# Second norm by Newton steps on GpSimd, routing spread over the last bodies and the first two chunks, and a DMA moved, in a one-core transformer block

## Chip, cores and metric

The kernel runs on one NeuronCore of one Trainium2 chip. The metric is device time in microseconds of one launch. Before the change the median of three runs is 356.93 us (355.28 to 359.19).

## What is computed

One transformer block with adaptive layer norm: 8 sequences of 256 tokens, width 128, all in fp32 precision. Cut to what matters:

```python
mod = (silu(c) @ wmod).reshape(8, 6, 1, 128)          # per sequence: sa, ca, ga, sb, cb, gb
ga, gb = guarded(ga), guarded(gb)                     # sign kept, size at least 0.25
h = layernorm(x) * (1 + ca) + sa
x = x + ga * attention(h)                             # 16 heads of 8 columns, softmax, output product
h = layernorm(x) * (1 + cb) + sb                      # the second norm
scores = softmax(h @ gate_w.T)                        # 8 experts
idx = top_k(scores + gate_b, 2)
cw = sum(one_hot(idx) * scores[idx])                  # routing weights
h1, h3 = h @ w1.T + b1, h @ w3.T + b3                 # every expert on every token, 256 columns each
y = swiglu(h1 * h3) @ w2.T + b2
x = x + gb * (sum(cw * y) + shared_expert(h))
```

layernorm is (x - mean) / sqrt(var + 1e-5). Every expert is computed for every token and weighted by cw, which is zero but for two.

## The kernel before

The five engines run programs of their own (PE is TensorE, DVE VectorE, ACT ScalarE, POOL GpSimd, SP the DMA queue), each in program order, and meet at semaphores. The order inside each program is written out by tables of numbers at the head of `block_kernel` (L45 to L80).

The **attention** is a pipeline of bodies, b from -2 to 7, of 16 slots each (`bodies`, `body(b, par)`); b = 2 to 5 are a loop. A body holds stages of neighbouring sequences: norm and projections of sequence b + 2, scores by query and their maxima of b + 1 (`scores_q`, L1192; `maximum`, L831), scores by key, exponentials and the attend products of b (`scores_k`, L1206; `exps`, L574; `attend`, L1220), output of b - 1 (`attendedT`, `concatT`, `output`, `residual`, L1250 and after). So the last body but one (b = 6) has no projections, and the last (b = 7) no projections and no maxima. A name that ends in `_AT` gives the slot of a body in which a piece stands. Before sequence b's scores by key, its maxima are written as rows into the query tile by small DMAs of SP (`maxima_rows`, L378): those of heads 8 to 15 in body b, those of heads 0 to 7 already in body b - 1. In body 0, SP also writes the guarded ga from columns to DRAM (L383), waits, and reads it back as broadcast rows (`gate_rows`, L385), which `residual(0)` in body 1 needs.

The **second norm and routing** work on chunks of four tiles of 128 tokens (two sequences), NC = 4. In the last body VectorE collects the variances of chunks 0 to 2 (`variances2`), ScalarE takes the root (`root2`, L593), VectorE the reciprocal and the normalised tiles (`inverse2`, `normalise2`), TensorE transposes them (`normed2T`, L1283), ScalarE scales and shifts them into a high part and a full copy (`h2_parts`, L604 and L606), VectorE takes the low part (`h2_lo`, L926), and TensorE multiplies with the gate matrix (`gate`). The routing weights come from VectorE (`logits_less_max`, `expert_scores`, `top`, `expert_weights`) with one exponential of ScalarE (`gate_exp`, L611), are transposed (`cwT_chunk`, L1304), written to DRAM and read back as broadcast rows `cwB`. Chunk 3 goes the same way inside chunk 0 of the expert part.

The **expert part** runs over chunks c = 0 to 3 and n = 0 to 8 (the shared expert and eight others). First layer: two half steps u of six matmuls (L1126 to L1128), each into one of three pairs of banks. ScalarE adds a bias (L692, L701), VectorE multiplies and clips (L1043 to L1055), ScalarE takes the sigmoid (L729), GpSimd multiplies with cwB (`expert`, L487) and with the sigmoid (`gate` of GpSimd, L496), VectorE joins (`weighted`, L1098), TensorE does the second layer two experts later (L1387, bias L1382). Chunk 0 is written out, with pieces of the last sequence and of chunk 3 beside it at half steps named by `_BY`; chunks 1 to 3 are a loop. After a chunk, `scaled` (ACT), `backT` (PE) and `finish` (L1104, DVE) give the output tile `yo`, which SP stores.

ScalarE's functions lie in tables, and an `ACT_TABLE_LOAD` stands ahead of an activation whose function the loaded table has not. The square root and the exponential need different tables; so do exponential and sigmoid.

## Time and profile before

| | |
|---|---|
| median of three runs | 356.93 us (355.28 to 359.19) |
| profiled execution, its own time | 360.72 us |
| its span, first to last instruction | 358.9 us |
| mean granted TensorE clock | 0.945 |
| busy: PE, DVE, ACT, POOL | 319.0, 291.5, 225.1, 183.2 us |
| start and bodies to -1 | to 35.7 us |
| bodies 0 to 7 | 35.7 to 199.15 us |
| chunks 0 to 3 and the last output | 199.15 to 358.9 us |

The profile is one execution. Times in it count from its first instruction. A busy share says little by itself here, since each stage has a different limit; a stage is read by what the engines wait for in it. The clock is a share of 2.4 GHz: 1.00 is 2.4 and 0.50 is 1.2 GHz.

### The profile page before, as it was taken

The page shows a single profiled execution, that of the slowest core. Times are in us where ns is not written, and L with a number is a line of the kernel's source. Part 1 is how long each engine was busy: PE and PEld are TensorE (multiplying, and loading weights), DVE is VectorE, ACT ScalarE, POOL GpSimd, SP SyncE. Part 2 cuts the span into 40 slices and gives each one's busy share as a digit, 9 for nine tenths or more (in the row PEclk, how much of TensorE's full clock was granted, in tenths as well). Part 3 has the DMA queues.
Part 4 walks back from the last instruction along what each step waited for, and adds up shares of the span by engine and source line. Part 5 has one row for each costly group of instructions (what it writes and reads, how often), then busy time and mean ns, then how long its engine had stood idle before and what let it go on. Part 6 is the DMA issues. An engine that isn't in the chain of part 4 may idle for free.

```text
span 358.9 us, 6652 instructions
## 1 busy us (share of the span) xinstructions
PE 319.0 (89%) x1932; PEld 234.4 (65%) x1932; DVE 291.5 (81%) x580; ACT 225.1 (63%) x417; POOL 183.2 (51%) x241
## 2 busy tenths in 40 slices
PE   1687896999999999999599999869999999999963
PEld 1556674777777686767377775646777777777731
DVE  6779973788888888887731899998999989998982
ACT  4625875787878878776794557554545545464541
POOL 2174657174735555479000053744677576766770
PEclk9958998999999999999786999999999999999995
DMA  6900001000000000000000041202111221222200
GB/s 187 331 13 3 5 10 54 2 2 5 4 2 5 2 2 2 2 3 5 2 2 0 8 117 59 57 15 76 46 70 64 89 58 58 72 74 64 83 29 29
DMA packets 9400, 15.35 MB, mean 43 GB/s; under 512 B 3080, under 2 KB 3600, under 8 KB 9248
## 3 DMA queue, kind: packets, MB, share of 16 engines
q1 hardware_dynamic: 9216, 14.78, 13.3%
q10 hardware_dynamic: 160, 0.28, 0.3%
q8 instruction: 11, 0.18, 0.2%
q14 instruction: 13, 0.11, 0.1%
HBM read 13.67 MB, written 1.12 MB: 41 GB/s over the span
## 4 chain that ended last, share of the span: by engine, by line
PE 66%; DVE 17%; issue 8%; ACT 3%; DMA 2%; POOLq 1%; SPq 1%; POOL 0%; DVEq 0%; ACTq 0%
PE bank L1126 10%; PE bank L1128 10%; PE bank L1127 10%; PE bank L1220 9%; PE bank L1192 7%; PE bank L1206 7%; PE bank L1387 6%; DVE M L831 3%; PE bank L1250 2%; DVE F L1098 2%; DVE F L1043 2%; DVE F L1052 1%; PE bank L1235 1%; DMA xs<-in_x 1%; DMA Qst<-mhl 1%
## 5 line engine op out<-in xcount | busy, mean ns | idle before, releaser
L831 DVE TENSOR_REDUCE M<-bank 128x2 f32<-128x512 f32 x128 | 85.5, 682 | 20.7 <-PE bank L1192 19.8
L496 POOL TENSOR_TENSOR F<-F 128x512 f32<-128x512 f32 x35 | 45.6, 1304 | 87.7 <-DVE F L1098 87.7
L574 ACT ACTIVATE F<-bank 128x512 f32<-128x512 f32 x128 | 73.9, 600 | 14.5 <-PE bank L1206 13.0
L1126 PE MATMUL bank<-Kx,w13h 128*128 (+1 forms) x144 | 69.4, 482 | 0.1
L1192 PE MATMUL bank<-Kx,Qst 128*128 128x512 f32 x128 | 59.5, 470 | 7.4 <-DVE M L831 6.6
L1206 PE MATMUL bank<-Qst,Kx 128*128 128x256 f32 x256 | 53.7, 296 | 7.4 <-ACT F L574 4.1
L692 ACT ACTIVATE F<-bank,b 128x512 f32<-128x512 f32 x36 | 24.8, 689 | 52.7 <-PE bank L1128 52.6
L1206 PEld LDWEIGHTS bank<-Qst,Kx 128*128 128x128 f32 x256 | 48.5, 198 | 13.5 <-ACT F L574 5.0
L1128 PE MATMUL bank<-Kx,w13h 128*128 (+1 forms) x144 | 56.7, 394 | 0.0
L1127 PE MATMUL bank<-Kx,w13l 128*128 (+1 forms) x144 | 56.5, 392 | 0.0
L487 POOL TENSOR_TENSOR F<-F,cwB 128x512 f32<-128x512 f32 x32 | 46.6, 1458 | 0.8 <-DMA cwB<-cw_scratch 0.8
L456 POOL TENSOR_SCALAR Kx<-stage,cols 128x256 fp32r<-128x256 f32 x96 | 45.4, 496 | 0.0
L1387 PE MATMUL bank<-F,w 128*128 128x512 f32 x72 | 39.0, 624 | 5.3 <-POOL F L496 3.5
L453 POOL TENSOR_TENSOR Qst<-stage,zcol 128x256 fp32r<-128x256 f32 x24 | 14.8, 617 | 55.7 <-DVE stage L814 43.7
L1220 PE MATMUL bank<-F,Vb 128*32 128x256 f32 x512 | 36.5, 405 | 0.3
L1192 PEld LDWEIGHTS bank<-Kx,Qst 128*128 128x128 f32 x128 | 25.3, 198 | 17.1 <-DVE M L831 9.3
L1126 PEld LDWEIGHTS bank<-Kx,w13h 128*128 128x128 f32 x144 | 27.2, 189 | 13.6 <-issue 7.9
L557 ACT ACTIVATE hiS<-bank,cols 128x512 fp32r<-128x512 f32 x32 | 23.4, 732 | 19.4 <-PE bank L1128 17.5
L1127 PEld LDWEIGHTS bank<-Kx,w13l 128*128 128x128 f32 x144 | 27.2, 189 | 12.0 <-issue 7.2
L1055 DVE TENSOR_SCALAR F<-F 128x512 f32<-128x512 f32 x36 | 32.4, 900 | 1.2
L1128 PEld LDWEIGHTS bank<-Kx,w13h 128*128 128x128 f32 x144 | 27.0, 187 | 6.1
L1043 DVE SCALAR_TENSOR_TENSOR F<-bank,b,F 128x512 f32<-128x512 f32 x36 | 26.7, 742 | 4.3 <-ACT F L692 4.2
(145 smaller groups left out, 577.7 us busy)
## 6 DMA issues: line engine op xcount, KB each, us to landing
cwB<-cw_scratch SPq DMA_DIRECT2D x32, 256.0 KB, 3.3
F<-in_w SPq DMA_DIRECT2D x1, 2304.0 KB, 9.0
Qst<-mhl SPq DMA_DIRECT2D x64, 4.0 KB
out_y<-ga_b SPq DMA_DIRECT2D x4, 256.0 KB
xs<-in_x SPq DMA_DIRECT2D x3, 256.0 KB, 4.5
w<-in_w SPq DMA_DIRECT2D x1, 576.0 KB, 9.9
ga_b<-ga_scratch SPq DMA_DIRECT2D x1, 512.0 KB, 5.5
xs<-in_x ACTq DMA_DIRECT2D x1, 256.0 KB, 4.6
```

Source lines behind the costliest of these rows:

```text
L456: last = pool.tensor_scalar(Kx[:, par, J * g + j, :], stage[:, 1, g, :].bitcast(fp32), cols[:, 3 + j:4 + j], 0.0, ALU.mult, ALU.add)
L487: pool.tensor_tensor(X[r], pg[r], cwB[:, r, :], ALU.mult).then_inc(x_ready, 1)
L496: pool.tensor_tensor(av[r], X[r], sg[r], ALU.mult).then_inc(a_ready, 1)
L574: act.activation(pt[i % PE_RING], bank[ST_BANK + i % 2][:], ACT.Exp, scale=SCALE)\
L831: dve.tensor_reduce(out=M[:, par, i % 2, 2 * (i // 2):2 * (i // 2) + 2], in_=bank[S_BANK + i % 2][:].rearrange("p (a k) -> p a k", a=2), a ...
L1126: pe.matmul(out, hi, rhi, start=True, stop=False)
L1127: pe.matmul(out, lo, rhi, start=False, stop=False)
L1128: return pe.matmul(out, hi, rlo, start=False, stop=True)
L1192: pe.matmul(bank[S_BANK + i % 2][:], Qst[par][:, g, qt * P:(qt + 1) * P], Kx[:, par, 2 * pair:2 * pair + 2, :].rearrange("p a b -> p (a b) ...
L1206: last = pe.matmul(bank[ST_BANK + h % 2][:, k * S:(k + 1) * S], Kx[:, par, h, k * P:(k + 1) * P], Qst[par][:, h // J, :], start=True, stop ...
L1220: last = pe.matmul(bank[PV_BANK][32 * j:32 * j + 32, (g % 2) * S:(g % 2 + 1) * S], V[par][:, k, h, :], pt[h % PE_RING][:, k * S:(k + 1) * ...
L1387: last = pe.matmul(bank[Y_BANK][:], w2[:, n, :], av[n % R], start=False, stop=n == NX - 1)
```

## The change

The second norm's inverse root is no longer taken by ScalarE's square root and VectorE's reciprocal. VectorE makes a first guess by an integer shift and subtraction on the bits (`halved2`, `seed2`), and GpSimd does three Newton steps of four small operations (`newton`). It is done in three parts: chunks 0 and 1 in body 6, chunk 2 in body 7, chunk 3 in chunk 0. GpSimd writes the normalised tiles of chunks 0 to 2, ScalarE those of chunk 3. Transposes and high and low parts of chunks 0 and 1 stand in body 6, their gate products, routing and transposed weights in body 7. Chunk 2 and chunk 3 are routed together in chunks 0 and 1 (EARLY is 2 instead of 3). The chunk loop is written out on every engine. SP sends the maxima's rows of body 1 ahead of the ga columns and reads ga back in body 1. The products of the other four modulation vectors move from body -1 to body 0 and the statistics of the first norm's later tiles by one slot. Some tiles lie in other places, and two memsets on GpSimd are gone.

```diff
-    VAR1_AT, STD_AT, RSTD_AT = 9, 12, 13
-    MODR_AT, MODR_OUT_AT, MOD1_AT, GUARD_AT = 1, 0, 1, 1
+    VAR1_AT, STD_AT, RSTD_AT = 10, 13, 14
+    MODR_AT, MODR_OUT_AT, MOD1_AT, GUARD_AT = 4, 5, 6, 6
     EXP_TABLE_AT = 13
...
-    X2T_AT, GATE_AT = (4, 6, 7), (8, 9, 11)
-    ROOT_AT, H2_AT, GEXP_AT = 1, (4, 6, 8), 12
...
+    X2T_AT, H2_AT, H2L_AT = (8, 11), ((9, 10), (12, 13)), (11, 14)
+    GATE_AT, LOG_AT, GEXP_AT = (0, 1), 2, 3
+    SCORE_AT, TOP_AT, WEIGHT_AT, VARB_AT = 4, (5, 8), 9, 12
+    CWT_AT, CWT_OUT_AT = 12, (13, 14)
...
+    OUT_BY, RES_BY, ST2_BY, VARC_BY, SEEDC_BY, NEWTON_BY, XN2_BY = 6, 7, (3, 8), 9, 10, (5, 6, 7), 15
...
             def body(b, par):
                 if has(b, 0):
                     maxima_rows(b, par, 1)
-                if at(b, 0):
-                    gate_rows()
+                if at(b, 1):
+                    sp.wait_ge(ga_out, DMA)
+                    sp.dma_start(ga_b[:].rearrange("p b d -> p (b d)"),
+                                 gad.rearrange("b d -> (b d)").partition_broadcast(P)).then_inc(ga_in, DMA)
                 if has(b, 1):
                     maxima_rows(b + 1, 1 - par, 0)
+                if at(b, 0):
+                    sp.wait_ge(g_chain, 5)
+                    sp.dma_start(gad.rearrange("b d -> d b"), gt[:, 0, :], allow_slow_non_contiguous=True)\
+                      .then_inc(ga_out, DMA)
...
+            def newton(part, n):
+
+                T = var_tiles[part]
+                step = 12 * part + 4 * n
+                if n == 0:
+                    pool.wait_ge(seed2_done, part + 1)
+                pool.tensor_tensor(shift1[:, T], rstd2[:, T], rstd2[:, T], ALU.mult).then_inc(newton2, 1)
+                pool.wait_ge(newton2, step + 1)
+                pool.tensor_tensor(shift1[:, T], shift1[:, T], std2[:, T], ALU.mult).then_inc(newton2, 1)
+                pool.wait_ge(newton2, step + 2)
+                pool.tensor_scalar(shift1[:, T], shift1[:, T], -0.5, 1.5, ALU.mult, ALU.add).then_inc(newton2, 1)
+                pool.wait_ge(newton2, step + 3)
+                pool.tensor_tensor(rstd2[:, T], rstd2[:, T], shift1[:, T], ALU.mult).then_inc(newton2, 1)
+                pool.wait_ge(newton2, step + 4)
...
             def body(b, par):
+                if at(b, NB - 2):
+                    for n in range(3):
+                        newton(0, n)
+                    normalise2(0)
+                    normalise2(1)
...
-            def root2(part):
-                act.wait_ge(std2_in, part + 1)
-                act.activation(std2[:, part_tiles[part]], std2[:, part_tiles[part]], ACT.Sqrt).then_inc(std2_done, 1)
...
+            def normalise2(c):
+                act.wait_ge(shift2_done, 2)
+                act.wait_ge(x2T_done, c - 1)
+                for k in range(CT):
+                    t = c * CT + k
+                    last = act.activation(xn2[c % 2][:, k * P:(k + 1) * P], xs[:, t, :], ACT.Identity,
+                                          bias=shift1[:, t:t + 1], scale=rstd2[:, t:t + 1])
+                last.then_inc(xn2_ready, 1)
...
+            def seed2(part):
+                T = var_tiles[part]
+                dve.tensor_scalar(rstd2[:, T].bitcast(mybir.dt.int32), std1[:, T].bitcast(mybir.dt.int32), -1.0, 1597463007.0,
+                                  ALU.mult, ALU.add).then_inc(seed2_done, 1)
...
             def cwT_chunk(c):
-                if c == 1:
-                    pe.wait_ge(rt_ready, NB - 1)
+                pe.wait_ge(cw_done, 1 if c < EARLY else 2)
+                if c == EARLY:
+                    pe.wait_ge(yo_ready, 1)
+                if c == EARLY + 1:
+                    pe.wait_ge(cwT_done, EARLY + 1)
...
-            chunk(0)
-            with pe.Fori(1, NC) as c:
+            for c in range(NC):
                 chunk(c)
```

Three places of the engines' orders, before and after. A row is one instruction with its line, its output, its input and what it waits for; the line numbers of the changed kernel are other ones.

**ScalarE between the last projections of body -1 and body 0.** hiS is the last high part of sequence 1, Vb its values, sigc the dummy of the table load, std the root of the later tiles, xn sequence 2's normalised tiles, F an exponential. Before:

```order
L565 ACTIVATE Vb<-bank 128x32x8 [waits v_mm,idle_zero]
L675 ACTIVATE std<-std 128x12 [waits std_in]
L557 ACTIVATE hiS<-bank,cols 128x512 [waits stage_ready,qk_mm]
L664 ACT_TABLE_LOAD
L664 ACTIVATE sigc<-zcol 128x1
L529 ACTIVATE xn<-xs,shift,rstd 128x128 [waits xnT_done,rstd_done]
L529 ACTIVATE xn<-xs,shift,rstd 128x128
L574 ACTIVATE F<-bank 128x512 [waits st_mm]
L537 ACTIVATE mhl<-bank 8x256 [waits mT_done]
L574 ACTIVATE F<-bank 128x512 [waits st_mm] x3
```

After:

```order
L608 ACTIVATE Vb<-bank 128x32x8 [waits v_mm,idle_zero]
L600 ACTIVATE hiS<-bank,cols 128x512 [waits stage_ready,qk_mm]
L714 ACT_TABLE_LOAD
L714 ACTIVATE sigc<-zcol 128x1
L725 ACT_TABLE_LOAD
L725 ACTIVATE std<-std 128x12 [waits std_in]
L572 ACTIVATE xn<-xs,shift,rstd 128x128 [waits xnT_done,rstd_done]
L572 ACTIVATE xn<-xs,shift,rstd 128x128
L617 ACT_TABLE_LOAD
L617 ACTIVATE F<-bank 128x512 [waits st_mm]
L580 ACTIVATE mhl<-bank 8x256 [waits mT_done]
L617 ACTIVATE F<-bank 128x512 [waits st_mm] x3
```

The root moved from ahead of the last hiS to behind the exponential's dummy, and three table loads stand where one stood.

**ScalarE in the last body.** mhl is a maximum's high part, std the second norm's root, gaB and Kx the full copy and high part of a chunk, sc the exponential of the routing, OT an attended group. Before:

```order
L537 ACTIVATE mhl<-bank 8x256 [waits mrow1,mT_done]
L593 ACT_TABLE_LOAD
L593 ACTIVATE std<-std 128x12 [waits std2_in]
L574 ACT_TABLE_LOAD [waits pv_mm]
L574 ACTIVATE F<-bank 128x512 [waits st_mm]
L581 ACTIVATE OT<-bank 128x256 [waits pv_mm]
L574 ACTIVATE F<-bank 128x512 [waits pv_mm,st_mm] x3
L604 ACTIVATE gaB<-bank,mod 128x256 [waits mod_rest,x2T_done]
L606 ACTIVATE Kx<-bank,mod 128x256
L604 ACTIVATE gaB<-bank,mod 128x256
L606 ACTIVATE Kx<-bank,mod 128x256
```

After:

```order
L580 ACTIVATE mhl<-bank 8x256 [waits mrow1,mT_done]
L617 ACTIVATE F<-bank 128x512 [waits pv_mm,st_mm]
L624 ACTIVATE OT<-bank 128x256 [waits pv_mm]
L617 ACTIVATE F<-bank 128x512 [waits pv_mm,st_mm] x2
L660 ACTIVATE sc<-lg 128x64 [waits lg_ready]
L617 ACTIVATE F<-bank 128x512 [waits pv_mm,st_mm] x2
L624 ACTIVATE OT<-bank 128x256 [waits otr_mm,pv_mm]
L617 ACTIVATE F<-bank 128x512 [waits pv_mm,st_mm] x5
L624 ACTIVATE OT<-bank 128x256 [waits pv_mm]
```

Root, both table loads and the parts of the chunks are gone from here; the routing's exponential stands after the fourth of the body's exponentials.

**GpSimd and ScalarE around expert 7 of chunk 0.** On GpSimd L539 is the product with the sigmoid of expert 6, L530 that with cwB of expert 7. Before (the same two operations are L496 and L487) nothing stands between them:

```order
L496 TENSOR_TENSOR F<-F 128x512 [waits w2_mm,sg_ready,yx_ready]
L487 TENSOR_TENSOR F<-F,cwB 128x512 [waits a_ready,cwB_in0,gm_ready]
L496 TENSOR_TENSOR F<-F 128x512 [waits w2_mm,sg_ready,yx_ready]
L487 TENSOR_TENSOR F<-F,cwB 128x512 [waits a_ready,cwB_in1,gm_ready]
```

After:

```order
L539 TENSOR_TENSOR F<-F 128x512 [waits w2_mm,sg_ready,yx_ready]
L470 TENSOR_TENSOR shift<-rstd 128x4
L472 TENSOR_TENSOR shift<-shift,std 128x4 [waits newton2]
L474 TENSOR_SCALAR shift<-shift 128x4 [waits newton2]
L476 TENSOR_TENSOR rstd<-rstd,shift 128x4 [waits newton2]
L482 TENSOR_TENSOR shift<-mv,rstd 128x4 [waits newton2]
L484 TENSOR_SCALAR shift<-shift 128x4 [waits shift2_done]
L530 TENSOR_TENSOR F<-F,cwB 128x512 [waits a_ready,cwB_in1,gm_ready]
```

On ScalarE L750 is the bias of expert 7's second product, L742 that of expert 8's first. After:

```order
L742 ACTIVATE F<-bank,b 128x512 [waits pg_ready,g_mm]
L776 ACTIVATE F<-F 128x512 [waits a_ready,gm_ready]
L750 ACTIVATE F<-bank,b 128x512 [waits pl_ready,l_mm]
L639 ACTIVATE hiS<-xs,shift,rstd 128x128 [waits x2T_done,shift2_done]
L639 ACTIVATE hiS<-xs,shift,rstd 128x128 x3
L742 ACTIVATE F<-bank,b 128x512 [waits pg_ready,g_mm]
L776 ACTIVATE F<-F 128x512 [waits a_ready,gm_ready]
```

Six small operations moved in between on GpSimd, and ScalarE's four tiles of chunk 3, which wait for their last, in between there.

## Rows read from the trace of the kernel before

**Rows 1.** Table by stage: from:to, us; busy us of PE, PEld, DVE, ACT, POOL; clock; DMA share, GB/s

```profile
57.40:77.70 20.30, 19.77 (x165) 14.89 (x164) 14.40 (x28) 15.17 (x31) 8.67 (x18) 0.94 0.01 2
77.70:97.00 19.30, 18.68 (x165) 14.59 (x165) 16.31 (x33) 15.68 (x33) 11.88 (x22) 1.00 0.01 3
...
154.60:171.50 16.90, 16.09 (x140) 11.62 (x139) 13.63 (x29) 11.79 (x26) 14.36 (x19) 1.00 0.01 4
171.50:199.15 27.65, 23.07 (x181) 17.50 (x179) 12.13 (x49) 19.41 (x39) 0.00 (x0) 0.75 0.00 1
199.15:242.00 42.85, 38.29 (x174) 27.19 (x171) 40.32 (x93) 27.36 (x42) 19.01 (x14) 0.98 0.20 52
242.00:277.00 35.00, 35.00 (x134) 24.99 (x133) 32.36 (x48) 17.94 (x29) 22.09 (x17) 0.97 0.20 67
```

**Rows 2.** Timeline, 41 to 58 us: start, us, engine, line, [idle before <- releaser]

```profile
41.59 0.40 SPq L383 DMA_DIRECT2D ga_scratch<-gt  x1
...
56.62 0.80 PE L1206 MATMUL bank<-Qst,Kx 128*128 128x256 f32 x2 [3.15 <-DMA Qst<-mhl]
57.35 1.94 PE L1220 MATMUL bank<-F,Vb 128*32 128x256 f32 x16
```

**Rows 3.** Timeline, 18 to 37 us

```profile
18.43 1.39 PE L1139 MATMUL bank<-siluT,F 128*128 128x8 f32 x8
...
34.02 0.33 DVE L781 SCALAR_TENSOR_TENSOR shift<-mv,rstd 128x12 f32<-128x12 f32 x1
34.14 1.28 ACT L664 ACT_TABLE_LOAD   x1
...
35.54 0.86 ACT L529 ACTIVATE xn<-xs,shift,rstd 128x128 f32<-128x128 f32 x2
...
36.31 0.58 ACT L574 ACTIVATE F<-bank 128x512 f32<-128x512 f32 x1
```

**Rows 4.** Timeline of the last body, 173 to 178 us

```profile
173.78 1.28 ACT L593 ACT_TABLE_LOAD   x1
...
176.01 1.28 ACT L574 ACT_TABLE_LOAD   x1
...
177.95 1.56 PE L1206 MATMUL bank<-Qst,Kx 128*128 128x256 f32 x4 [4.12 <-ACT F L574]
```

**Rows 5.** Timeline of the last body but one

```profile
158.57 1.86 POOL L456 TENSOR_SCALAR Kx<-stage,cols 128x256 fp32r<-128x256 f32 x4
...
163.14 0.48 PE L1192 MATMUL bank<-Kx,Qst 128*128 128x512 f32 x1
```

**Rows 6.** Groups of GpSimd and ScalarE by form: xcount | busy us, mean ns | idle before

```profile
L456 POOL TENSOR_SCALAR Kx<-stage,cols 128x256 fp32r<-128x256 f32 x96 | 45.4, 496 | 0.0
L453 POOL TENSOR_TENSOR Qst<-stage,zcol 128x256 fp32r<-128x256 f32 x24 | 14.8, 617 | 55.7 <-DVE stage L814 43.7 <-PE bank L1206 12.0
...
L427 POOL MEMSET zcol<- 128x1 f32 x1 | 0.1, 100 | 0.3 <-POOLq L1474 0.3
...
L604 ACT ACTIVATE gaB<-bank,mod 128x256 f32<-128x256 f32 x8 | 4.6, 575 | 0.3 <-PE bank L1283 0.3
```

**Rows 7.** Timeline: first and last of twelve gate products in a row, last body

```profile
188.00 0.27 PE L1126 MATMUL bank<-gwh,Kx 128*128 128x8 f32 x1
...
189.25 0.25 PE L1128 MATMUL bank<-gwl,Kx 128*128 128x8 f32 x1
```

**Rows 8.** Chain that ended last: bias matmuls of chunks 1 and 2

```profile
254.11 0.86 PE bank L1382 x2
...
288.07 0.86 PE bank L1382 x2
```

**Rows 9.** Timeline of a steady step, chunk 3

```profile
337.89 0.69 ACT L701 ACTIVATE F<-bank,b 128x512 f32<-128x512 f32 x1 [0.16 <-PE bank L1128]
...
339.53 1.30 POOL L496 TENSOR_TENSOR F<-F 128x512 f32<-128x512 f32 x1 [0.97 <-DVE F L1098]
340.14 0.69 ACT L692 ACTIVATE F<-bank,b 128x512 f32<-128x512 f32 x1 [1.57 <-PE bank L1128]
```

374 lines of the change are left out of this document (192 added, 182 removed).

## Prediction

> **What bounds the kernel now.** I read the table by stage first, then the timeline around every place where TensorE is idle, then the groups by tile, then the same places in the instruction order of both kernels. The table [rows 1] has six stages: two middle heads' bodies of the attention, the last body but one, the last body, chunk 0 and chunk 1 of the expert part. A middle body (77.70 to 97.00) takes 19.3 us at full clock with every engine between 60 and 97% busy; chunk 1 takes 35.0 us with TensorE busy throughout. Three stages are out of line. The body after the gate columns' transfer takes 20.3 us behind a wait of 3.15 us. The last body takes 27.65 us at a mean granted clock of 0.75, although it has no scores by query and VectorE is busy for 12.1 us only. Chunk 0 takes 42.85 us, 7.9 more than chunk 1, with VectorE busy for 40.3. The change works on all three; it also touches the start, which it may not have meant to.
>
> **Part A, the gate columns' transfer: -4.4 us.** The transfer goes out on SP at 41.59 [rows 2]; SP waits for its landing and then issues the broadcast, and only behind both the maxima's rows of body 1. TensorE's first scores by key of that body wait 3.15 us for those rows [rows 2]. When it starts again at 56.62 it is slow: a pair of score matmuls takes 0.80 and sixteen attend matmuls 1.94, and the body is 20.3 us long where the next is 19.3 [rows 1, 2]. I price the whole at 3.15 + 1.0 for that longer body + 0.25 for the first slow pair. In the new order the rows of body 1 go ahead, and SP waits for the columns' landing behind the second half's rows, which TensorE needs only at slot 8. From the old issue to the broadcast is about 9 us, one half body. If the columns' small packets hold up the rows queued behind them, up to 3 us come back. Range -5 to -1.5.
>
> **Part B, the start: -1.0 and +4.5 us.** The four modulation products leave body -1, where they take 1.39 us on TensorE [rows 3]; in body 0 they cost some tenths of a us again. I take -1.0 (between -1.4 and 0). Against that, three numbers of the table each went up by one slot: variances, square root, reciprocal. The load of the exponential table did not move: it stays at slot 13 and stands ahead of the square root in the code of a slot. So ScalarE now loads the exponential table, loads the square root's, takes the root, and loads the exponential table once more ahead of the first exponential. The order shows it. Before, the load at 34.14 is the only one and the first exponential starts at 36.31 [rows 3]. Now from 34.14: two loads and two small activations 3.0 us (1.28 twice, and 0.2 each, as the one between the load's end at 35.42 and the normalise at 35.54 shows), then VectorE's reciprocal and shift (0.2 + 0.33 [rows 3]) as normalise waits for them, two normalised tiles 0.86, a third load 1.28: the first exponential at about 39.9 to 40.1, 3.7 us late. VectorE waits in order at its reciprocal meanwhile and holds the maxima, so TensorE has nothing else. A gap of this length cost about 1 us of slow matmuls after it at 56.62 [rows 2]; that makes 3.7 + 0.8. Bounds: +2.6, the two loads alone, to +6.
>
> The Trainium skill, "ScalarE: Activation LUTs", section "What ACT_TABLE_LOAD costs", states about 1.28 us for the load and about 1.38 us of drain, 2.66 us for each switch. The trace has 1.28 us and the next activation right behind it in both places where one follows [rows 3, 4]. By the page's figure this part would be about 2.8 us dearer, and the kernel near 354.
>
> **Part C, the last body but one: +3.0 us.** It takes 16.9 us [rows 1] and now gets the second norm of chunks 0 and 1. GpSimd ends its copies at 160.43 [rows 5] and goes on to three Newton steps of four dependent small operations, then eight tiles. The nearest rows are 0.50 us for a scaled tile of 256 columns, 0.62 for a sum of the same size, and 0.10 for a memset of one column [rows 6]. I take 0.30 for a small operation with its wait and 0.37 for a tile of 128 columns: 3.6 + 4 x 0.37 puts chunk 0's tiles at 165.5 and chunk 1's at 167.0. TensorE's slot 8, which now waits for chunk 0's tiles, starts at 163.14 [rows 5] and will be some 1 us later anyway through VectorE's added aggregates: a stall of about 1 us. ScalarE gets eight activations of 0.575 us [rows 6], 4.6 us in all, of which the body has room for some: it is busy for 11.8 of 16.9 [rows 1], but they all sit in slots 9 to 13, where two matmul banks of lead do not cover them, so 2 us of it show. Bounds +1.5 (ScalarE's room covers all but the stall) to +6 (a small operation at 0.5).
>
> **Part D, the last body: -8.0 us.** What goes first is the wait. ScalarE switches to the square root and back, 1.28 us each, with VectorE's variances between, and TensorE waits 4.12 us [rows 4]. What goes next is the slow clock: over the 27.65 us the mean is 0.75, that is some 20.7 us of full-clock time, of which 4 are the wait [rows 1, 4]. So the body's own work is about 17 us. It loses three chunks' transposes and one chunk's gate products, twelve matmuls of which take 188.00 to 189.50, 1.5 us [rows 7], and gets eight small transposes of the routing weights. I expect 19 to 20 us: about 16 of work, and waits between the four attends and the routing chain, which runs on VectorE in dependent steps and must end by slot 12. 27.65 to 19.6 is -8.0. If the clock sinks again through half of it, as it did for a body full of 8-column matmuls, 3 to 4 us of this do not come. If it stays up and the chain is not late, it is -10.
>
> **Part E, chunks 0 and 1: 0 us.** Before, the two take 42.85 + 35.0 = 77.85 us [rows 1]. TensorE's own need: two full chunks of 33.96 (the bias matmul of one chunk to that of the next [rows 8]) less 2.2 for two second layers (0.86 each, as the bias matmul) and one back transpose that chunk 0 has not, plus what stands beside: 24 gate products and 32 transposes and output products at the 0.12 us of a small matmul [rows 7], 6.7. That makes 72.4. VectorE's need is about the same, its 72.7 us [rows 1] less some 3 us of the first routing part, which now ends earlier. So 5.4 us could come. But the new places cost waits that the old ones had not. The largest: ScalarE normalises chunk 3 behind the second product of expert 7 in chunk 0 and waits there for GpSimd's shift. In a steady step ScalarE is at that place at 338.6 (337.89 + 0.69), GpSimd ends the gate that precedes the shift at 340.83, and ScalarE's next activation would start at 340.14 [rows 9]. Six small operations later it is 342.6, four tiles of about 0.45 make 344.4: some 4 us behind, of which VectorE's own extra work hides one. I take 3.0. The Newton steps ahead of experts 5 and 6 delay the product with the weights, 0.5 each. Transposing chunk 2's weights waits for the store buffer of chunk 0, about 1 us. The exponential table still costs its two loads. With the small waits of the gates for VectorE (0.4 before, three places now) that is 5.4 or a little more, so nothing is left over. Bounds: -5 if TensorE's lead hides these, +3 if none is hidden. The chunk loop written out is priced at nothing: the loop's chunks keep their 33.96 from one to the next [rows 8], which is the matmuls' own pace, so there is no branch cost to save.
>
> **Sum.** The profiled execution took 360.72 us (span 358.9), 3.8 over the median of 356.93. -4.4 - 1.0 + 4.5 + 3.0 - 8.0 + 0 = -5.9. From 360.72 that is 354.8; I put the same difference on the median and predict **351.0 us**.
>
> **Rivals.** (1) The spread-out work hides: Part E gives -4 and the last body -10, so 345. For it: both engines need only 70 to 72 us. Against it: the order puts ScalarE's wait where nothing stands to cover it. (2) The clock: the last body has less for TensorE per us than before and the gates stand in its first two slots, so it is granted 1.2 GHz for a good half; +4, so 355. For it: the clock fell twice there before [rows 1]. Against it: the 4.12 us wait that came ahead of the first fall is gone. (3) Slower: GpSimd's small operations. There are 12 in the last body but one, 4, 4 and 6 in chunk 0, all dependent, and nearly all their extra time reaches TensorE or ScalarE. Each 0.1 us more per operation costs 1.2 + about 1.0 us. At 0.3 the gain is 5.9; at 0.57 it is gone; at 0.74, above the 0.62 of a sum of 256 columns but far below the 1.30 of one of 512 [rows 6, 9], the kernel is over 1% slower: 361 and more. Against it: a memset of one column takes 0.10. (4) The transfer is not really out of the way: the rows queued behind it land late and the wait moves to slot 8 of body 1, +3, so 354.
>
> **Chances.** My forecast 0.45 (348 to 354), rival 1 0.20, rivals 2 and 4 together 0.25, rival 3 0.07, the rest to something unseen. The range takes in rival 1's 345 and rival 2's 355 with the ends of the Newton price: 343.5 to 358.5. About 1% (353.4 and 360.5) is what a measurement of this kernel can tell from no change: faster by more 0.67, within it 0.26, slower by more 0.07.
>
> **What would show it.** Three table loads and no exponential before about 39 us in the start; no wait for the maxima's rows at 53 to 57; the last body but one near 20 us with a short wait of TensorE for GpSimd's tiles; the last body near 19.6 with a clock of at least 0.9; in chunk 0 a wait of ScalarE for GpSimd's shift of 3 to 4 us; chunks 2 and 3 unchanged at 34 us. I am wrong if the start is not later by 3 us or more, if small operations on GpSimd take over 0.5 us, or if the last body keeps a clock under 0.8.

## The result: 4% slower, where a gain of 1.7% was forecast

The changed kernel takes 372.12 us (median of 4 runs, 370.81 to 372.96); the kernel before, run beside it, takes 356.90 (355.28 to 359.19). The ratio is 1.0412, with a 95% interval of 1.0362 to 1.0463. The forecast was 351.0 (343.5 to 358.5): wrong in sign and outside its range. Ratios compare fast executions alone, and an execution more than 1.5% above the fastest of its kernel counts as slow; that leaves e13 three of its six executions, one of them unusually short, and over all six its ratio is 0.994 and not 0.988.

The profiled execution took 372.54 us, span 370.5, against a span of 358.9 before. That is 11.6 us; the medians are 15.2 apart, because the execution of before that the forecast was worked from was 3.8 above its median and this one is 0.4 above.

### The profile page after: what moved, and what is told of

The parts are those of the page before. It is cut to its first block, busy times and chain, and to the rows that moved or that the text cites. A ratio compares the mean times of both kernels' runs of the same rounds, so it can differ in the third digit from the quotient of the medians.

```text
span 370.5 us, 6427 instructions
## 1 busy us (share of the span) xinstructions
PE 322.0 (87%) x1932; PEld 234.4 (63%) x1932; DVE 286.5 (77%) x571; ACT 223.0 (60%) x417; POOL 197.4 (53%) x289
## 4 chain that ended last, share of the span: by engine, by line
PE 68%; DVE 12%; ACT 7%; issue 6%; POOL 4%; DMA 1%; POOLq 0%; DVEq 0%; ACTq 0%
PE bank L1169 11%; PE bank L1171 11%; PE bank L1170 11%; PE bank L1262 8%; PE bank L1234 7%; PE bank L1442 7%; PE bank L1248 6%; DVE M L877 2%; PE bank L1294 2%; PE bank L1279 1%; DVE F L1141 1%; DVE F L1088 1%; DMA xs<-in_x 1%; POOL Kx L460 1%; ACT F L617 1%
## 5 line engine op out<-in xcount | busy, mean ns | idle before, releaser
L617 ACT ACTIVATE F<-bank 128x512 f32<-128x512 f32 x128 | 73.6, 599 | 16.5 <-PE bank L1248 15.2
L539 POOL TENSOR_TENSOR F<-F 128x512 f32<-128x512 f32 x35 | 45.5, 1300 | 68.1 <-DVE F L1141 61.9
L1234 PE MATMUL bank<-Kx,Qst 128*128 128x512 f32 x128 | 61.1, 481 | 7.6 <-DVE M L877 6.4
L742 ACT ACTIVATE F<-bank,b 128x512 f32<-128x512 f32 x36 | 24.8, 688 | 56.1 <-PE bank L1171 56.1
L1248 PE MATMUL bank<-Qst,Kx 128*128 128x256 f32 x256 | 52.8, 292 | 4.4 <-DVE stage L860 3.4
L530 POOL TENSOR_TENSOR F<-F,cwB 128x512 f32<-128x512 f32 x32 | 45.7, 1428 | 0.2
L457 POOL TENSOR_TENSOR Qst<-stage,zcol 128x256 fp32r<-128x256 f32 x24 | 14.7, 611 | 54.1 <-DVE stage L860 42.0
L1088 DVE SCALAR_TENSOR_TENSOR F<-bank,b,F 128x512 f32<-128x512 f32 x36 | 26.8, 744 | 17.2 <-ACT F L742 16.7
L1169 PE MATMUL bank<-stage,w13h 128*128 128x512 f32 x72 | 36.3, 505 | 0.6 <-DVE F L1088 0.6
L1169 PE MATMUL bank<-Kx,w13h 128*128 128x512 f32 x72 | 34.8, 483 | 0.0
L750 ACT ACTIVATE F<-bank,b 128x512 f32<-128x512 f32 x36 | 24.7, 687 | 12.5 <-PE bank L1171 11.9
L1099 DVE TENSOR_SCALAR F<-F 128x512 f32<-128x512 f32 x36 | 30.3, 842 | 1.2
L1096 DVE SCALAR_TENSOR_TENSOR F<-bank,b,F 128x512 f32<-128x512 f32 x36 | 26.8, 743 | 5.7 <-ACT F L750 5.7
L1170 PE MATMUL bank<-stage,w13l 128*128 128x512 f32 x72 | 29.9, 415 | 0.0
L1171 PE MATMUL bank<-stage,w13h 128*128 128x512 f32 x72 | 29.8, 415 | 0.0
## 6 DMA issues: line engine op xcount, KB each, us to landing
w<-in_w SPq DMA_DIRECT2D x1, 576.0 KB, 12.3
```

Of the source, the lines that this page charges most:

```text
L530: pool.tensor_tensor(X[r], pg[r], cwB[:, r, :], ALU.mult).then_inc(x_ready, 1)
L539: pool.tensor_tensor(av[r], X[r], sg[r], ALU.mult).then_inc(a_ready, 1)
L617: act.activation(pt[i % PE_RING], bank[ST_BANK + i % 2][:], ACT.Exp, scale=SCALE)\
L1169: pe.matmul(out, hi, rhi, start=True, stop=False)
L1170: pe.matmul(out, lo, rhi, start=False, stop=False)
L1171: return pe.matmul(out, hi, rlo, start=False, stop=True)
```

## The profile after

**Where the time went.** The spans can be cut at the same TensorE instructions in every trace: the start of the fourth attend of body 1, of body 5 and of body 6, the last attend of all, and the bias matmuls of chunks 1, 2 and 3. This table holds the distances, in us, read from the timeline of TensorE. It covers the experiments too; they are told below.

```
                     start  bodies  last    last   to bias  bias     bias     rest
                            2 to 5  but one body   chunk 1  1 to 2   2 to 3
before               57.35  97.97   16.65   26.18  55.80    33.96    33.96    37.0
e9 loop written out  55.56  99.02   16.63   23.72  55.77    33.96    33.96    37.0
e8 transfer          53.79  97.39   16.63   25.93  54.86    33.96    33.94    37.0
e13 transfer again   52.53  97.41   16.63   26.80  57.37    33.96    33.96    37.0
e11 e8, modulation   53.50  97.53   16.64   25.92  54.86    33.97    33.96    37.0
after                57.08  97.39   23.82   18.54  57.67    44.43    34.32    37.3
e1 weights late      56.38  97.50   22.93   18.54  57.67    40.55    34.33    37.3
e2 root first        51.97  97.49   22.93   18.84  59.45    44.94    34.32    37.3
e3 VectorE tiles     56.73  97.43   25.40   19.19  59.47    44.21    34.32    37.3
e4 rows spread       55.81  97.41   22.89   18.82  53.52    41.17    34.32    37.3
e5 e3, GpSimd quiet  56.20  97.42   23.10   18.22  57.75    44.75    34.32    37.3
e6 one Newton step   56.06  96.96   20.65   18.85  59.50    44.94    34.32    37.3
e7 all corrections   52.09  97.41   23.04   18.59  53.56    42.40    34.32    37.3
e10 e7, exp. later   52.21  96.93   21.57   18.58  53.55    43.27    34.32    37.3
e12 e7, low half     51.81  96.94   23.11   17.04  51.82    41.37    34.32    37.3
```

The first five kernels are versions of the kernel before, the others of the changed one. A stretch whose code two kernels share still differs between executions: by 1.8 us in the fifth column (57.67 and 59.45), by 1.8 in the start of before and e9, and by 3.1 in their sort of last body (23.72 to 26.80). A difference below 2 us between two single traces shows little by itself; where several kernels share a stretch, all of their traces are used below.

Table by stage of the changed kernel, for [rows 1]: from and to, length, busy us of PE, PEld, DVE, ACT, POOL with counts, granted clock, DMA share, GB/s. The stages are the last body but one, the last body, chunk 0 up to the wait at 240, its end and the start of chunk 1, the rest up to chunk 2's bias, and chunk 2 to 3.

```profile
154.50:178.30 23.80, 18.49 (x146) 13.16 (x146) 15.47 (x40) 14.83 (x32) 21.56 (x38) 0.93 0.01 2
178.30:197.80 19.50, 17.75 (x161) 12.10 (x160) 9.41 (x40) 11.66 (x25) 4.48 (x15) 0.91 0.02 6
197.80:240.00 42.20, 37.01 (x158) 27.18 (x155) 32.32 (x61) 21.28 (x37) 22.84 (x30) 0.95 0.17 53
240.00:263.00 23.00, 22.42 (x88) 15.65 (x88) 17.83 (x34) 14.15 (x23) 9.26 (x7) 0.95 0.14 51
263.00:299.00 36.00, 29.58 (x113) 20.71 (x112) 30.04 (x49) 16.08 (x26) 19.58 (x15) 0.91 0.18 53
299.00:333.30 34.30, 34.30 (x133) 24.26 (x133) 31.73 (x47) 18.08 (x29) 22.72 (x18) 1.00 0.22 70
```

The last body has become what was forecast, 18.5 us at a clock of 0.91 where it took 26.2 at 0.75. The last body but one went from 16.65 to 23.82. The large loss is the last but one row of this table: 36 us in which TensorE is busy for 29.6.

**The start**, for [rows 2, 3]. Timelines of SP and of ScalarE:

```profile
39.70 13.91 SPq L381 DMA_DIRECT2D Qst<-mhl  x7
53.66 0.45 SPq L395 DMA_DIRECT2D ga_scratch<-gt  x1
```

```profile
32.59 1.28 ACT L714 ACT_TABLE_LOAD   x1
...
34.09 1.28 ACT L725 ACT_TABLE_LOAD   x1
35.39 0.21 ACT L725 ACTIVATE std<-std 128x12 f32<-128x12 f32 x1
36.10 0.88 ACT L572 ACTIVATE xn<-xs,shift,rstd 128x128 f32<-128x128 f32 x2 [0.50 <-DVE shift L827]
36.99 1.28 ACT L617 ACT_TABLE_LOAD   x1
38.29 0.60 ACT L617 ACTIVATE F<-bank 128x512 f32<-128x512 f32 x1
```

The rows for body 1's maxima now go out ahead of the gate columns, and TensorE no longer waits for them. The three table loads stand where the instruction order put them. The last two have an activation 0.02 us behind their end (in the kernel before it is 0.01, at 35.43 and 177.30 behind the loads of [rows 3, 4]): the drain that the Trainium skill ("ScalarE: Activation LUTs", "What ACT_TABLE_LOAD costs") adds to a load does not show here either. What the loads cost appears on TensorE:

```profile
36.91 0.47 PE L1248 MATMUL bank<-Qst,Kx 128*128 128x256 f32 x2 [3.40 <-DVE stage L860]
...
38.94 0.80 PE L1248 MATMUL bank<-Qst,Kx 128*128 128x256 f32 x2
```

**The last body but one**, for [rows 5, 6]: a group by form, then the timelines of GpSimd and TensorE.

```profile
L493 POOL TENSOR_SCALAR hiS<-xs,mv,rstd 128x128 f32<-128x128 f32 x12 | 9.4, 795 | 0.3 <-POOL rstd L476 0.2
```

```profile
159.55 0.20 POOL L470 TENSOR_TENSOR shift<-rstd 128x8 f32<-128x8 f32 x1
...
162.98 6.22 POOL L493 TENSOR_SCALAR hiS<-xs,mv,rstd 128x128 f32<-128x128 f32 x8
```

```profile
163.29 0.48 PE L1234 MATMUL bank<-Kx,Qst 128*128 128x512 f32 x1
166.16 0.66 PE L1331 MATMUL bank<-ident,hiS 128*128 128x128 f32 x4 [2.15 <-POOL hiS L493]
...
167.22 1.81 PE L1262 MATMUL bank<-F,Vb 128*32 128x256 f32 x16
```

Twelve small operations take 3.4 us, 0.29 each with its wait, as priced. The tiles take 0.78 each, priced at 0.37. TensorE waits 2.15 us at its slot 8, and the sixteen attend matmuls behind take 1.81 where 1.07 is usual.

That stall is not the same in every execution. e1, e2 and e4 run the same code in this body. There the clock is already down ahead of slot 8, and TensorE, being later, waits 0.63 to 0.80 us only. In e1:

```profile
160.91 1.94 PE L1262 MATMUL bank<-F,Vb 128*32 128x256 f32 x16
...
165.61 0.65 PE L1331 MATMUL bank<-ident,hiS 128*128 128x128 f32 x4 [0.63 <-POOL hiS L493]
```

The body takes 22.9 us in all three, and 23.82 here.

**Chunks 0 and 1**, for [rows 7, 9]: TensorE's three waits for something other than a bank, with what follows them, and a gate without a wait.

```profile
226.38 0.27 PE L1169 MATMUL bank<-gwh,Kx 128*128 128x8 f32 x1 [1.90 <-DVE Kx L967]
...
228.29 0.88 PE L1169 MATMUL bank<-stage,w13h 128*128 128x512 f32 x1
229.39 0.63 PE L1171 MATMUL bank<-stage,w13h 128*128 128x512 f32 x1
...
238.72 0.81 PE L1331 MATMUL bank<-ident,hiS 128*128 128x128 f32 x4 [3.29 <-ACT hiS L639]
...
248.07 0.17 PE L1169 MATMUL bank<-gwh,Kx 128*128 128x8 f32 x1
...
249.88 0.40 PE L1171 MATMUL bank<-stage,w13h 128*128 128x512 f32 x1
...
273.28 1.01 PE L1354 MATMUL bank<-ident,cw 128*8 128x128 f32 x4 [5.66 <-DVE ga_b L1148]
...
274.94 0.63 PE L1171 MATMUL bank<-stage,w13h 128*128 128x512 f32 x1
```

Behind each wait the next six to nine matmuls of 512 columns are slow, most at 0.63 us and started 0.43 apart, not 0.23: about 1.6 us more each time. The longest wait is for VectorE's write of the store buffer. What VectorE does ahead of it, and GpSimd at the same time:

```profile
257.00 1.21 DVE L995 TENSOR_TENSOR lg<-sc,r 128x64 f32<-128x64 f32 x1
258.25 1.22 DVE L996 TENSOR_TENSOR xn<-lg,gbb 128x64 f32<-128x64 f32 x1
...
260.88 0.22 DVE L1006 TENSOR_TENSOR xn<-xn,r 128x64 f32<-128x64 f32 x1
...
272.46 0.68 DVE L1148 TENSOR_TENSOR ga_b<-bank,xs 128x512 f32<-128x512 f32 x1
```

```profile
256.83 1.30 POOL L539 TENSOR_TENSOR F<-F 128x512 f32<-128x512 f32 x1 [3.29 <-DVE F L1141]
258.09 1.29 POOL L530 TENSOR_TENSOR F<-F,cwB 128x512 f32<-128x512 f32 x1
```

An operation of this size takes 0.22 us with GpSimd idle and 1.2 when it meets one of GpSimd's: 257.00 ends at 258.21 and 258.25 at 259.47, each within 0.1 us of the end of GpSimd's operation. VectorE is behind TensorE from 256 on, and the store buffer comes at 273.

**Later chunks**, for [rows 8]: the bias matmuls of chunks 2 and 3 in the chain that ended last.

```profile
299.00 1.05 PE bank L1437 x2
333.32 1.05 PE bank L1437 x2
```

## The experiments

All ratios are to the kernel before, run on the same chip; the changed kernel itself was at 1.0412. They were run on four chips (e1 to e4, e5 to e8, e9 to e11, e12 and e13), so times of different groups are compared by their ratios. An interval is 0.3 to 0.9% wide to either side, so the difference between two kernels is good to some 2 to 4 us; what a single stretch cost is read from the traces.

**e1: the weights' transposes moved.**

```diff
-    CWT_BY, CWT_OUT_BY = (28, 30), (28, 30)
+    CWT_BY, CWT_OUT_BY = (31, 32), (31, 32)
```

> The changed kernel with one line of numbers altered: the routing weights of chunks 2 and 3 are transposed behind the first-layer halves 31 and 32 of the expert part and not 28 and 30 (their copies on ScalarE too). Theory: TensorE's 5.66 us of waiting at 273.28 is a matter of place. The transpose stands at half 28 and needs the store buffer of chunk 0, which VectorE frees at half 27 behind thirteen routing operations; it gives away the lead of three halves that TensorE has through its banks. Moved behind it, the wait and the 1 to 2 us of slow matmuls that follow go: 372.1 less 5.5 to 7.5, so 365 to 366.5. Rival: VectorE is itself the bound of chunk 1 (it is busy for 3.9 of every 4 us from 258 to 274). Then TensorE waits as long for a bank a few halves on, and the time falls by under 2 us: 370 to 372.

Measured: 367.47 us, ratio 1.0275 (1.0205 to 1.0344), span 365.2. The 5.66 us wait is gone. In its place stand short ones for VectorE's bank (1.9 in all, 0.6 in the changed kernel) and for GpSimd's product (1.9, 0.8 there). Bias 1 to 2 falls from 44.43 to 40.55. So about 3.9 us were the place, where the theory had 5.5 to 7.5 and the rival under 2; the new waits, 2.4 us of them, are the lateness of VectorE and of GpSimd behind it, which the rival had named.

**e2: root ahead of the exponential table.**

```diff
-    VAR1_AT, STD_AT, RSTD_AT = 10, 13, 14
+    VAR1_AT, STD_AT, RSTD_AT = 9, 12, 13
```

> The changed kernel with the start's three numbers as before: variances, square root and reciprocal of the first norm in slots 9, 12 and 13 of the first body, ahead of the load of the exponential table at slot 13. Theory: the two added table loads and the late first exponential cost 3.5 us net of what the moved modulation gives, so 372.1 less 3 to 4: 368 to 369. Rival: the start's gap was covered, since the fourth attend of body 1 comes within 0.4 us of where it was before; then the gate columns' move gave nothing either, and the time stays at 371.5 to 372.5.

Measured: 367.35, ratio 1.0271 (1.0211 to 1.0330). ScalarE's timeline:

```profile
31.74 1.28 ACT L714 ACT_TABLE_LOAD   x1
...
33.14 0.86 ACT L572 ACTIVATE xn<-xs,shift,rstd 128x128 f32<-128x128 f32 x2
33.91 0.57 ACT L617 ACTIVATE F<-bank 128x512 f32<-128x512 f32 x1
```

The first exponential is at 33.91 and not 38.29, and the start 5.1 us shorter; the rival, that the gap was covered, falls. Over all traces of the changed kernel with the root behind the exponential's dummy (57.08, 56.38, 56.73, 55.81, 56.20, 56.06) and with it ahead (51.97, 52.09, 52.21, 51.81) the difference of the means is 4.4 us; with e11's 53.50, the same start on the kernel before, it is 4.1.

**e3: VectorE makes the eight tiles,** in slots 7 and 8; GpSimd's two calls go.

```diff
                     for n in range(3):
                         newton(0, n)
-                    normalise2(0)
-                    normalise2(1)
...
+                    if at(b, NB - 2) and i in XN2_AT:
+                        normalise2(XN2_AT.index(i))
```

> The changed kernel with the eight normalised tiles of chunks 0 and 1 made by VectorE, in slots 7 and 8 of the last body but one, and not by GpSimd; the Newton steps stay on GpSimd. Theory: GpSimd takes 0.78 us for each tile of 128x128 with two operands by token, so TensorE waits 2.15 us at 166.16 and then runs slow. On VectorE four tiles take about 1.2 us and start at 163.0, so the wait falls to 0.5 or less, and the slow attend behind it goes: 372.1 less 2 to 3.5, so 368.5 to 370. Rival: the Newton chain (3.4 us) is what is late, and VectorE's maxima are held behind it instead: no gain, 371.5 to 373.

Measured: 374.37, ratio 1.0450 (1.0381 to 1.0518), above the changed kernel's 1.0412 and not apart from it within the intervals. The theory's gain did not come. VectorE and TensorE:

```profile
163.32 3.45 DVE L969 TENSOR_SCALAR hiS<-xs,mv,rstd 128x128 f32<-128x128 f32 x4
```

```profile
166.83 0.76 PE L1341 MATMUL bank<-ident,hiS 128*128 128x128 f32 x4 [3.13 <-DVE hiS L969]
```

A tile takes 0.86 us on VectorE while GpSimd splits weights beside it.

**e4: chunk 3's steps and both gates moved, on top of e1.**

```diff
-    OUT_BY, RES_BY, ST2_BY, VARC_BY, SEEDC_BY, NEWTON_BY, XN2_BY = 6, 7, (3, 8), 9, 10, (5, 6, 7), 15
-    X2T_BY, H2_BY, H2L_BY = (9, 16), ((9, 10), (16, 17)), (11, 18)
-    GATE_BY, LOG_BY, GEXP_BY = (13, 20), (14, 20), 21
-    SCORE_BY, TOP_BY, WEIGHT_BY = 22, (23, 25), 26
+    OUT_BY, RES_BY, ST2_BY, VARC_BY, SEEDC_BY, NEWTON_BY, XN2_BY = 6, 7, (3, 8), 9, 10, (5, 6, 7), 17
+    X2T_BY, H2_BY, H2L_BY = (9, 19), ((9, 10), (19, 20)), (11, 21)
+    GATE_BY, LOG_BY, GEXP_BY = (15, 23), (15, 23), 23
+    SCORE_BY, TOP_BY, WEIGHT_BY = 24, (25, 27), 28
```

> As the first of these runs, and besides chunk 3's normalise on ScalarE at half 17 and not 15, its transposes at 19, its gate at 23, the gate of chunk 2 at 15 and not 13, the routing at 24, 25, 27 and 28. Theory: all three long waits of TensorE in chunks 0 and 1 (1.90 for the low half of the gate's operand, 3.29 for ScalarE's wait for GpSimd's shift, 5.66 for the store buffer) come from where a step stands and not from the engines' load; each is followed by 1 to 2 us of slow matmuls. All go: 372.1 less 11 to 14, so 358 to 361, with the expert part of chunks 0 and 1 at about 90 us where it is 101.2. Rival: VectorE has no room, the waits turn up as waits for its banks: 364 to 368.

Measured: 364.42, ratio 1.0204 (1.0134 to 1.0274), span 361.2. The two waits of 1.90 and 3.29 are gone; the gate of chunk 3 now waits 1.45 for its low half. Last attend to chunk 2's bias: 94.7 us, 102.1 in the changed kernel, 89.8 before. The theory had 11 to 14 for it; 7.4 came, and the time lies where the rival had put it (364 to 368). Its waits for VectorE's banks are there, 1.5 us of them. So the places explain the two waits, and not all of the loss.

**e5: as e3, with GpSimd waiting until the tiles are done.**

```diff
                         newton(0, n)
+                    pool.wait_ge(xn2_ready, 2)
```

> As the third run (VectorE makes the eight tiles), and GpSimd waits for both chunks' tiles before it splits weights. Theory from that run's trace: VectorE's tile of 128x128 took 0.86 us while GpSimd ran beside it, against 0.34 where GpSimd was idle in the kernel before (182.19 there). Alone, four tiles take 1.4 us; TensorE's wait falls from 3.13 to about 1 us, and the time is 3 to 4 us under that run's 374.4: 370.5 to 371.5. Rival: the tile is slow because of its own operands and GpSimd has nothing to do with it; then the wait stays at 3 us and the time at 374.

Measured: 372.20, ratio 1.0371 (1.0296 to 1.0446).

```profile
164.34 1.11 DVE L970 TENSOR_SCALAR hiS<-xs,mv,rstd 128x128 f32<-128x128 f32 x4
```

```profile
165.51 0.66 PE L1342 MATMUL bank<-ident,hiS 128*128 128x128 f32 x4 [0.79 <-DVE hiS L970]
```

The same four tiles take 1.11 us in place of 3.45: 0.28 each. The only edit is that GpSimd stands still, so GpSimd is what made them slow. The body is 2.3 us shorter than in e3, yet at 23.10 it is no better than the 22.9 with the tiles on GpSimd. In this trace, as in e1, e2 and e4, the clock falls ahead of slot 8.

**e6: one Newton step for chunks 0 and 1.** It leaves out the other two, so the root is less exact.

```diff
-                    for n in range(3):
-                        newton(0, n)
+                    newton(0, 0)
```

> The changed kernel with one Newton step in place of three for chunks 0 and 1; it leaves out the other two, so the norm of these chunks is less exact. GpSimd's tiles start 2.25 us earlier. Theory: TensorE's wait for GpSimd at 166.16 (2.15 us) goes, and with it the slow matmuls behind it: the last body but one falls from 23.8 to 20.5 to 21.5, the time by 2.5 to 3.5. Rival: GpSimd's tiles at 0.78 us each keep chunk 1 late, and ScalarE's activations for the gate in slots 9 to 13 are the price; then the body stays above 22.5 and the time falls by under 1.5.

Measured: 370.80, ratio 1.0340 (1.0263 to 1.0416). The body takes 20.65, and TensorE does not wait for GpSimd at all. The clock of the stage:

```profile
153.00:173.70 20.70, 16.87 (x149) 12.31 (x151) 15.48 (x39) 14.88 (x32) 19.90 (x30) 1.00 0.01 3
```

The granted clock stays at full speed, where the changed kernel had 0.93. Against the changed kernel's trace, where the clock too was up until the stall, the body is 3.2 us shorter, 2.25 for the steps taken out and the rest for the slow matmuls. Against e1, e2 and e4 it is 2.3 shorter; there the clock fell before the stall, behind waits that e6 has as well (0.75 and 0.87 us for VectorE's maxima) and that brought no fall in e6. So the 3.2 holds a share that is the clock of one execution.

**e7: the corrections together.** The edits of e2 and e5, chunk 0's transposes in slot 9, e4 with the exponential at 24, routing at 25, 26, 28, 29, weights at 32 and 33.

> The corrections together: VectorE's tiles with GpSimd quiet, chunk 0's transposes a slot later, the start's root first, chunk 3's normalise at half 17, its transposes at 19, the gates at 15 and 23, exponential at 24, routing at 25, 26, 28, 29, the weights' transposes at 32 and 33. Theory: what each showed alone adds up, -5 for the start, -3 in the last body but one, -10 in chunks 0 and 1: 18 below the changed kernel, so 354 to 357 on a chip where the kernel before takes 359, a ratio of 0.985 to 0.995. Rival: gains overlap, since one wait moves into the room that another left: 359 to 362, a ratio of 1.00 to 1.01.

Measured: 360.36, ratio 1.0030 (0.9986 to 1.0073): the rival's range. The start kept its gain, the last body but one has none in this trace (23.04), and chunks 0 and 1 gained 6.1 and not 10. In e10, with the same code in that body, it took 21.57: the clock did not fall at its head there. So VectorE's tiles beside a quiet GpSimd can give 1 to 2 us, and did so in one trace of four (e5, e7, e10, e12).

**e8 and e13: before, with the gate columns' transfer alone moved**, as in the change's diff of SP's program; the same kernel twice.

> The kernel before with only the gate columns' transfer moved, as the change has it; the modulation stays. Theory: the 3.15 us wait at 56.62 and the slow matmuls behind it go, ratio 0.985 to 0.989 (-4 to -5.5 us). Rival: the columns' small packets hold up the rows of the second half, a wait comes at slot 8 of body 1, ratio 0.993 to 1.00.

> The kernel before with only the gate columns' transfer moved, a second time, for a narrower interval. Theory: 0.987 to 0.992, from the 3.6 us of the first time. Rival: the first ratio of 0.990 was scatter and the true one is 0.995 or more, since the kernel before waits in other places when it is earlier here.

Measured: 355.72, ratio 0.9897 (0.9812 to 0.9982); then 356.48, ratio 0.9882 (0.9829 to 0.9936) on three executions and 0.994 over all six, so the second run does not decide between its theory and its rival. The fourth attend of body 1 is at 53.79 and 52.53. In the kernel before it is at 57.35, but in e9, which shares this code, at 55.56: the means are 3.3 us apart, and 4.4 at the fourth attend of body 5. No wait for rows comes at slot 8.

**e9: before, with the chunk loop written out alone.**

```diff
-            with pe.Fori(1, NC) as c:
+            for c in range(1, NC):
                 chunk(c)
```

(and so on each of the five engines)

> The kernel before with the chunk loop written out and nothing else. In every run of the changed kernel a later chunk takes 34.32 us from bias matmul to bias matmul, before 33.96. Theory: the loop is not why; chunks keep 33.96 and the ratio is 0.995 to 1.005. The 0.36 comes from the bias product on 8 partitions and what stands beside it. Rival: instructions of code that runs once cost more to fetch; then chunks take 34.2 or more here too, ratio 1.003 to 1.01.

Measured: 358.57, ratio 1.0022 (0.9975 to 1.0069). Bias matmuls in the chain:

```profile
250.87 0.86 PE bank L1382 x2
284.83 0.86 PE bank L1382 x2
```

33.96 us from one to the next. The loop costs nothing either way. The bias product with b2 on 8 partitions takes 1.05 and not 0.86, 0.19 of the 0.36; the other 0.17 was not traced.

**e10: as e7, with the exponential two halves later** (GEXP 26, scores 27, choices 28 and 30, weights 31, transposes 34 and 35).

> As the run with all corrections, but ScalarE's exponential of the second routing part at half 26 and not 24, scores at 27, choices at 28 and 30, weights at 31, their transposes at 34 and 35. In that run and in the changed kernel ScalarE loads the table and then waits for VectorE's logits (3.08 us at 250.67 in the fourth run), and VectorE then waits 3.21 us for ScalarE. Theory: this mutual wait is most of what is left in chunk 1 (42.40 us from bias to bias against 33.96), so it falls by 2 to 4 us, the time from 360 to 356 to 358. Rival: VectorE's thirteen operations beside GpSimd are the bound; then they only move, within 1 us of 360, or the late weights hold up chunk 2.

Measured: 360.58, ratio 1.0065 (1.0029 to 1.0101). ScalarE's wait for the logits is gone, yet VectorE still stands idle at the same place:

```profile
248.14 0.75 DVE L1099 SCALAR_TENSOR_TENSOR F<-bank,b,F 128x512 f32<-128x512 f32 x1 [3.10 <-ACT F L742]
```

ScalarE in turn waits for TensorE there, whose matmuls run at 0.63 us behind a wait of 1.48 for the gate's low half. The theory of the mutual wait falls, and the rival holds: the waits only moved. The gate's wait is what e12 takes away.

**e11: before, with the transfer and the modulation moved.**

> The kernel before with the gate columns' transfer moved and the rest of the modulation in body 0, both as in the change; root, reciprocal and table as before. Theory: the two parts that paid, -3.6 for the transfer (the eighth run's fourth attend at 53.79 against 57.42) and -1.8 for the modulation (51.97 in the second run), with nothing that cost: ratio 0.983 to 0.988, fourth attend of body 1 at 51.5 to 52.5. Rival: the modulation's 1.8 us was the clock of that one execution; then the ratio is that of the transfer alone, 0.990.

Measured: 355.78, ratio 0.9948 (0.9895 to 1.0001), the fourth attend at 53.50, between the 53.79 and 52.53 without the modulation's move. So the modulation shows no gain, as the rival had it. Its reason, the clock of one execution, does not fit: four traces of the changed kernel with the root ahead agree on 51.8 to 52.2. Something else of the change gives the start a further 1 us or so, and no run isolates it.

**e12: as e7, the gate's low half a half step earlier.**

```diff
-    X2T_BY, H2_BY, H2L_BY = (9, 19), ((9, 10), (19, 20)), (11, 21)
+    X2T_BY, H2_BY, H2L_BY = (9, 19), ((9, 10), (19, 20)), (11, 20)
```

> The run with all corrections, and VectorE makes the low half of chunk 3's gate operand behind half 20 and not 21. There TensorE waited 1.46 us for it at 243.26, and nine of the matmuls behind the gate (246.30 to 250.0) then ran at 0.63 us where 0.40 is usual. Theory: the wait and the slow matmuls belong together, 1.5 and 1.7 us; in the changed kernel the same gate without a wait (248.07) had normal matmuls behind it. Both go: 3 us less, chunk 0 to chunk 1 included, a ratio of 0.992 to 0.998. Rival: the gate's twelve products of 8 columns bring the slow clock by themselves, or VectorE's routing takes the lead away all the same: under 1.5 us, ratio 1.000 to 1.004.

Measured: 357.38, ratio 0.9964 (0.9935 to 0.9994), 0.66% or 2.4 us under e7; in the traces the two stretches around the gate are 2.8 us shorter. TensorE in e7, then in e12:

```profile
243.26 0.27 PE L1180 MATMUL bank<-gwh,Kx 128*128 128x8 f32 x1 [1.46 <-DVE Kx L976]
...
247.00 0.63 PE L1181 MATMUL bank<-stage,w13l 128*128 128x512 f32 x1
```

```profile
239.40 0.17 PE L1180 MATMUL bank<-gwh,Kx 128*128 128x8 f32 x1
...
242.97 0.40 PE L1181 MATMUL bank<-stage,w13l 128*128 128x512 f32 x1
```

The same twelve gate products stand in both. Without the wait ahead of them the clock does not fall: this wait costs its own 1.5 us and about as much again. Not every wait of that length does. Two of e7's waits for a bank of VectorE, 1.48 us each, have matmuls at full speed behind them:

```profile
261.57 0.50 PE L1180 MATMUL bank<-stage,w13h 128*128 128x512 f32 x1 [1.48 <-DVE F L1107]
261.92 0.40 PE L1181 MATMUL bank<-stage,w13l 128*128 128x512 f32 x1
```

In e12 the same wait, at 256.53, is followed by seven matmuls of 0.63.

## Why the prediction was wrong, by its parts

**Parts A and B: the sum was right, and the two large terms.** Predicted -0.9 for the start, measured -0.85 up to body 5 (-0.27 and -0.58 in the table). The transfer was put at -4.4 and gave 3.3 at the fourth attend of body 1 and 4.4 by body 5, by the means of two traces each (e8, e13, e9 and before). The two extra table loads were put at +4.5 and cost 4.1 to 4.4 (e2). The modulation was put at -1.0 and shows nothing (e11); about 1 us came from something not in the sum. That the two fall together is luck. It also hides the sign of being wrong that was named: the first exponential is 2.0 us later than before (38.29 against 36.31), not 3 or more, as the start up to the loads ran 1.5 us ahead; against e2's 33.91 it is 4.4. The forecast that this step hurts, read from the order of three numbers against a fourth, was its best one.

**Part C, +3.0, bounds 1.5 to 6; measured +7.2, and +6.2 to +6.3 in e1, e2 and e4.** The mis-sized term is the tile: 0.37 us, scaled from [rows 6], and 0.78 measured. These tiles take two operands by token, the row had one; half the size took 1.6 times as long. (No run changes the number of operands alone.) The small operation at 0.30 was right (0.29). That made TensorE's stall 2.15 and not 1, in the one trace where the clock was up until then. The second omission was the clock: [rows 2] had shown slow matmuls behind a wait, and Part B had priced them, but Part C did not, and they come in this body either behind the stall or ahead of it. e6, without either, still has a body 4.0 us longer than before. What stands in it are TensorE's waits for ScalarE's activations (1.23 us) and for VectorE's work (0.75, 0.87 and 0.96; the kernel before has 0.66 of that kind). The first of these was priced at 2; for the second the sum had only the later start of slot 8. No run took them away one by one, so their split stays open.

**Part D, -8.0; measured -7.6.** As forecast, clock 0.91 included; rival 2 did not happen. The last body of the kernel before varies between traces, 23.72 to 26.80, and that of the changed one from 17.04 to 19.19, so an agreement within half a us is partly luck.

**Part E, 0, bounds -5 to +3; measured +12.3** (and 12.7 to 14.7 in e2, e3, e5 and e6, which share this code). This is where the sign went. Three steps of it failed.
- "Transposing chunk 2's weights waits for the store buffer of chunk 0, about 1 us": it waited 5.66, and 3.9 us of it went with the place (e1). The order showed TensorE's step at half 28 and VectorE's write at half 27, behind seventeen small routing operations (256.51 to 271.12). I took the wait as if VectorE kept pace; nothing in the sum asked how far behind it would be.
- "So 5.4 us could come": the room came from adding busy times, with VectorE's routing at its price beside an idle GpSimd. In chunk 1 GpSimd is at work, and four of the operations take 1.2 us in place of 0.22. With the waits moved (e7, e12) the two chunks are still 3.4 to 6.2 us above before. The room was not there. The four stretched operations are 4 us together; no run takes GpSimd's work away beside them, so what share of the loss is theirs is not shown. Part of the 5.4 was a wait for VectorE's routing that the kernel before already had in chunk 0, a warning in its trace that the prediction did not read:

```profile
241.35 1.02 PE L1304 MATMUL bank<-ident,cw 128*8 128x128 f32 x4 [2.79 <-DVE cw L974]
```
- The waits were added at their own length: 3.0 for ScalarE's (3.12 measured, and 3.29 on TensorE), 0.4 for the gates (1.90). Each brought about 1.6 us of slow matmuls behind it. e12 shows this pair directly, for one wait.

The chunk loop at nothing was right (e9). Chunks 2 and 3 were to be unchanged; they are 0.7 us longer in all.

**The rivals.** Rival 3 looked in the right direction, at dependent work on GpSimd, and at the wrong operation: the small ones were as cheap as hoped. It was the one case on the slow side, and had 0.07. No rival had TensorE queued behind VectorE's routing, though the order showed that row and the trace of before had such a wait, and a wait of one engine for the current step of an engine behind it is just what a lead of three banks cannot hide.

**What beats what.** The transfer alone has 0.9897 (0.9812 to 0.9982) and, over all six executions of e13, 0.994; with the modulation it has 0.9948 (0.9895 to 1.0001); the whole change with its places corrected (e12) has 0.9964 (0.9935 to 0.9994). These intervals overlap, so no best version is shown. What is shown is that the corrected change is about level with the transfer alone: beside it, the rest gives no gain that was measured.

## What to carry to other kernels

When a step is moved, ask for each of its waits how far the engine waited for is behind at that point, not whether it has room on average; an engine that leads through its banks must not wait for the step that the follower is just doing. Give a new wait of TensorE two prices, its own length and the slow matmuls that may follow it, here 1.6 us; not every wait brought them. Compare a stage over all traces that share its code, since one trace can differ by 2 us. Take the price of an operation from a row with the same operands and with the same engine at work beside it.
